# POOL adds the softmax probabilities of two heads in one operation

### Which function is being tuned?

```python
q, k = rope(hn @ Wq + bq), rope(hn @ Wk + bk)       # hn: normalized h, times gamma, plus beta
attn = softmax(where(tril, q @ k.T * dk ** -0.5, -inf))
x = layernorm(h + (attn @ (hn @ Wv + bv)) @ Wo + bo + h)
out = layernorm(x + (silu(x @ Wg) * (x @ Wu)) @ Wd)  # Wg, Wu, Wd: int32 / 127
```

### What was edited?

For each unit POOL used to issue two operations, one for each head, of up to 512 columns on 128 partitions; now it issues one over both heads, 2 x 512 columns. The semaphore `summed` counts units instead of heads, and all that wait on it are rescaled. In the former order the add of a head waited for the add two places before it on POOL; now it waits for the one just before it.

```diff
@@ POOL
-                    for a in range(2):
-                        sums = acc[:, blk % 2, a, q0:NB]
-                        probs = pt[:, u % SLOTS, a, q0:NB]
-                        if j == 0:
-                            last = nc.gpsimd.tensor_tensor(acc[:, 0, a, 0:P], probs[:, 0:P],
-                                                           ones_f[:, 0:1].broadcast_to([P, P]), ALU.mult)
-                            if a == 1:
-                                last.then_inc(summed, 1)
-                        elif j == 1:
-                            last = nc.gpsimd.tensor_tensor(sums, pt[:, (u - 1) % SLOTS, a, q0:NB], probs, ALU.add)
-                            if a == 1:
-                                last.then_inc(summed, 4 if blk > 0 else 3)
-                        else:
-                            pool.wait_ge(summed, it * (2 * NU) + (2 * u + a - 1))
-                            nc.gpsimd.tensor_tensor(sums, sums, probs, ALU.add).then_inc(summed, 1)
-
+                    sums, probs = acc[:, blk % 2, :, q0:NB], pt[:, u % SLOTS, :, q0:NB]
+                    if j == 0:
+                        nc.gpsimd.tensor_tensor(acc[:, 0, :, 0:P], probs[:, :, 0:P],
+                                                ones_f[:, 0:1].unsqueeze(1).broadcast_to([P, 2, P]), ALU.mult)
+                    elif j == 1:
+                        nc.gpsimd.tensor_tensor(sums, pt[:, (u - 1) % SLOTS, :, q0:NB], probs, ALU.add)\
+                          .then_inc(summed, 2)
+                    else:
+                        pool.wait_ge(summed, it * NU + u)
+                        nc.gpsimd.tensor_tensor(sums, sums, probs, ALU.add).then_inc(summed, 1)
@@ ScalarE, exp_unit
-                    act.wait_ge(summed, it * (2 * NU) + 2 * (u - SLOTS + 1))
+                    act.wait_ge(summed, it * NU + (u - SLOTS + 1))
@@ TensorE, sums
-                pe.wait_ge(summed, it * (2 * NU) + 2 * units_to(blk + 1))
+                pe.wait_ge(summed, it * NU + units_to(blk + 1))
```

### What does the profiler show before the change?

One profiled execution on the slowest core, in us unless ns is written; L12 is line 12 of the kernel. 1 busy time (PEld: TensorE's weight loads), 2 busy tenths in 40 slices (PEclk: granted clock), 3 DMA queues, 4 the chain that ended last, 5 costly groups with the idle time before them and its releaser, 6 DMA issues.

```text
span 2194.3 us, 38908 instructions
## 1 busy us (share of the span) xinstructions
PE 2071.4 (94%) x15488; PEld 1311.8 (60%) x15488; DVE 1547.7 (71%) x2181; ACT 915.0 (42%) x1262; POOL 1399.4 (64%) x1206
## 2 busy tenths in 40 slices
PE   6889999999999999899999999999999989899997
PEld 5555555555555555555555555555555545788986
DVE  6677767677778776767777777777777763666654
ACT  4534444444344444344444444443443444434432
POOL 2467777777787866587778787878787868000000
PEclk9999999999999999999999999999999999899999
DMA  6412121212111122122121212121212131222200
GB/s 207 141 35 63 39 64 39 64 40 63 35 49 44 52 64 63 57 60 68 44 59 43 60 43 60 44 59 30 55 29 59 25 121 54 70 99 75 98 10 29
DMA packets 116155, 132.25 MB, mean 60 GB/s; under 512 B 15249, under 2 KB 71185, under 8 KB 115729
## 3 DMA queue, kind: packets, MB, share of 16 engines
q1 hardware_dynamic: 115984, 129.92, 20.1%
HBM read 56.47 MB, written 39.85 MB: 44 GB/s over the span
## 4 chain that ended last, share of the span: by engine, by line
PE 65%; DVE 22%; DMA 4%; issue 4%; SPq 3%; ACT 1%; POOL 1%; ACTq 0%; DVEq 0%
PE o_ps L1256 14%; DVE mpart L872 8%; PE m_ps L1195 8%; PE s_ps L1216 5%; PE s_ps L1220 4%; PE s_ps L1222 4%; PE s_ps L1218 4%; DMA rot<-qr 4%; SPq L385 3%; PE x_ps L1150 3%; DVE qc L899 3%; PE x_ps L1238 2%; PE x_ps L1263 2%; PE x_ps L1152 2%; PE x_ps L1151 2%
## 5 line engine op out<-in xcount | busy, mean ns | idle before, releaser
L560 POOL TENSOR_TENSOR acc<-acc,pt 128x512 f32<-128x512 f32 (+3 forms) x1024 | 1197.7, 1202 | 206.2 <-ACT pt L614 205.9
L614 ACT ACTIVATE pt<-s_ps 128x1024 f32<-128x1024 f32 (+3 forms) x640 | 544.2, 895 | 687.8 <-PE s_ps L1222 332.3
L872 DVE TENSOR_REDUCE mpart<-m_ps 128x2 f32<-128x1024 f32 (+2 forms) x576 | 625.0, 1085 | 290.4 <-PE m_ps L1195 208.1
L1256 PE MATMUL o_ps<-pt,v 128*64 128x512 f32 (+3 forms) x2560 | 536.6, 540 | 0.0
L1195 PE MATMUL m_ps<-qk 64*128 64x512 f32 (+3 forms) x1280 | 287.9, 446 | 56.9 <-DVE mpart L872 51.4
L1195 PEld LDWEIGHTS m_ps<-qk 64*128 64x128 f32 x1280 | 120.4, 184 | 361.8 <-DVE mpart L872 212.5
L1256 PEld LDWEIGHTS o_ps<-pt,v 128*64 128x64 f32 x2560 | 158.9, 136 | 221.4 <-issue 201.3
L555 POOL TENSOR_TENSOR acc<-pt 128x512 f32<-128x512 f32 (+1 forms) x128 | 166.4, 1321 | 159.7 <-ACT pt L614 159.7
L1216 PE MATMUL s_ps<-qk 64*128 64x512 f32 (+3 forms) x1280 | 252.9, 391 | 0.0
L1222 PE MATMUL s_ps<-aux,ones_r 64*128 64x512 f32 (+3 forms) x1280 | 234.2, 362 | 0.0
L1220 PE MATMUL s_ps<-qk 64*128 64x512 f32 (+3 forms) x1280 | 234.1, 362 | 0.0
(11 more groups left out here) (168 smaller groups left out, 2886.2 us busy)
## 6 DMA issues: line engine op xcount, KB each, us to landing
rot<-qr SPq DMA_DIRECT2D x512, 64.0 KB, 2.0
attn<-o_sum SPq DMA_DIRECT2D x64, 256.0 KB, 2.3
o_raw<-attn SPq DMA_DIRECT2D x8, 2048.0 KB, 8.9
v<-v_far SPq DMA_DIRECT2D x16, 768.0 KB, 5.4
v_far<-v_part SPq DMA_DIRECT2D x48, 256.0 KB, 2.0
w_raw<-in_wqkv SPq DMA_DIRECT2D x34, 128.0 KB, 5.0
v_far<-v SPq DMA_DIRECT2D x16, 256.0 KB, 2.5
v<-v_far SPq DMA_DIRECT2D x16, 256.0 KB, 4.8
```

Source lines behind the costliest of these rows:

```text
L560: nc.gpsimd.tensor_tensor(sums, sums, probs, ALU.add).then_inc(summed, 1)
L614: nc.scalar.activation(pt[:, u % SLOTS, :, q0:NB], s_ps[:, two:two + 2, q0:NB], ACT.Exp, scale=SCALE)\
L872: nc.vector.tensor_reduce(dst, m_ps[:, :, 0:w], AX.X, ALU.max, negate=True).then_inc(maxed, 1)
L1256: last = nc.tensor.matmul(o_ps[rows, q0:NB], v[par][:, j, rows], pt[:, u % SLOTS, a, q0:NB], start=(j == 0), stop=(j == n - 1), skip_group ...
```

### How long did it take before?

| | |
|---|---|
| median of 3 runs | 2203.88 us (2197.83 to 2204.17) |
| the profiled execution, its own time | 2196.1 us |
| its span | 2194.3 us |
| mean granted TensorE clock | 0.987 |
| busy: TensorE matmul / VectorE / ScalarE / POOL | 2071.4 / 1547.7 / 915.0 / 1399.4 us (94 / 71 / 42 / 64%) |
| chain that ended last: PE / DVE / POOL | 65% / 22% / 1% |
| DVE L899, L906, L925 (512 columns): count, mean | 128, 1108 ns; 120, 1157 ns; 64, 893 ns |
| idle of ScalarE before exps, ended by POOL | 89.1 us in 31 waits |
| idle of the score weights (PEld L1216) ended by the exp | 4.9 us |

### What was predicted before the run?

The prediction took TensorE to bound the attention stage (94% of the span matmul). Late maxima of 13 to 28 us, less up to 5 us won, made 8 to 23 us slower: 2219 us, between 2201 and 2242.

### What happened to the run time?

The kernel now needs 3.6% more time.

The changed kernel takes 2283.67 us (median, 2278.92 to 2288.56) against 2201.57 us (2197.83 to 2204.17) of the kernel before: a ratio of 1.0363, 95% interval 1.0341 to 1.0385. It is 82 us slower, where 15 us were forecast, and above the range of 2201 to 2242 us. The lines after the POOL code stand six lines higher than before (L872 is now L866, L899 L893, L906 L900, L925 L919).

A forecast was written before the change was run, and what follows sets the result against it.

The forecast's parts named there:

- VectorE and POOL take turns by whole operations: Attention rotation: a VectorE subtraction took 1.67 us instead of 0.68, ending 0.54 us after the POOL add it met.
- One reading behind this step: Rotation: the POOL adds after the held-up subtraction are longer by about the subtraction's own time.
- Adds of twice the length double the stretch: Rotation additions and subtractions, and divisions: stretches of 0.43, 0.48 and 0.21 us about double, 126 us more on VectorE.
- 10 to 22% of it, 13 to 28 us, reaches TensorE: Late maxima at TensorE: VectorE holds 22% of the last chain, so 13 to 28 of its added 126 us arrive.
- POOL saves 60 to 120 us: 592 fewer POOL operations save 60 to 120 us busy time; up to 5 us returns through exps waiting for POOL.
- The way to the other side: Case for faster: VectorE idle absorbs waits, fewer POOL meetings, earlier slots win back 5 us; 2194 us, faster 0.13.

### Why was the prediction right in its direction and far too low in its size?

The main cause of the 82 us (2201.57 to 2283.67 us, ratio 1.0363, 1.0341 to 1.0385): POOL's adds are twice as long, and VectorE's operations that read two arrays of SBUF stand still until the add they meet is over, so TensorE waits for the row maxima behind them. Three runs show it. With all of the change kept but each unit's columns cut into two fused adds of 2 x 256, the time was 2204.16 us, equal to the kernel before within 0.2%; counting by units and waiting for the add just before, which that kernel keeps, cost nothing measurable. With the rotation's addition and subtraction replaced by reductions of one input (cosine part and rounded part left out), which POOL doesn't hold up, the kernel with the change took 2175.80 us and the one without it 2172.13 us: 3.7 us are left of 82.

Point by point:

- *VectorE and POOL take turns by whole operations, read from one subtraction of 1.67 us in the trace of before.* Right. After the change the longest additions and subtractions grew from 1.775 and 1.676 us to 2.878 and 2.793, while the least stayed at 0.68; with one input none of 248 took more than 0.689 us. The one subtraction was typical: in both kernels 166 of the 248 operations took longer than 0.78 us, and every one of them ended 0.545 to 0.556 us after a POOL operation. The Trainium skill says so too: "SBUF — State Buffer", in "SBUF: two separate sides", describes the pair of ports that the two engines share as locked for the whole of an instruction, and "Who interferes with whom" names two SBUF inputs as what makes a VectorE instruction contend with a POOL one that reads SBUF. This trace agrees with both (2.73 us beside an add, 0.68 without). One reading behind this step was off: the POOL add behind that subtraction was longer by 0.44 us (1.45 for 384 columns, which take 1.01 in the median), not by about the subtraction's own 0.68; nothing in the sum hangs on it.
- *Adds of twice the length double the stretch, 126 us more on VectorE.* Near, a little high. The addition went from 1.108 to 1.505 us in the mean, the subtraction from 1.157 to 1.491 and the division from 0.893 to 1.022: stretches 1.9, 1.7 and 1.6 times as long, 128 x 0.397 + 120 x 0.334 + 64 x 0.129 = 99 us. VectorE as a whole was 103 us busier.
- *10 to 22% of it, 13 to 28 us, reaches TensorE, by VectorE's 22% share of the chain that ended last.* This step failed, and it alone carries the miss. The kernel with the adds cut in two differs from the changed one by the length of an add, and so their number: 105.2 us of VectorE's busy time (1545.9 to 1651.1) and 79.5 us of time, 76%. In their profiled executions the span grows by 74.1 us, 70%; TensorE's wait for the maxima grows by 62.1 (51.1 to 113.2) and its matmuls' busy time by 11.7, at nearly the same granted clock (0.980 and 0.978). The chain agrees: VectorE's share went from 22% of 2194.3 us to 25% of 2278.1, some 87 us (the shares are whole per cents, 22 us each), and all other shares together hardly moved.
- *POOL saves 60 to 120 us, and up to 5 us of it come back where exps wait for POOL.* Nothing came back: the wait of TensorE's score weights for the exp went from 4.9 to 5.7 us. POOL's saving, 137 us of busy time and so a little over that, became idle time, since POOL was not what TensorE waited for.
- *The way to the other side: VectorE's idle time takes up the longer waits, and fewer POOL operations mean fewer meetings.* Idle time took up a quarter of the longer stretch (30% by the profiled spans). The meetings did not become fewer: 166 of the 248 operations were held up before and after, for 0.66 us each in the mean before and 1.22 after.

Why a share of busy time or of the chain could not say how much reaches TensorE is seen when the kernels are ordered by VectorE's busy time ("of one input": the operation replaced by a reduction):

| kernel | VectorE busy, us | time, us |
|---|---|---|
| before, addition and subtraction of one input | 1443.5 | 2172.13 |
| after, both of one input | 1446.2 | 2175.80 |
| after, subtraction of one input | 1514.8 | 2201.95 |
| after, each unit's columns cut in two adds | 1545.9 | 2204.16 |
| before | 1547.7 | 2203.45 |
| after, addition of one input | 1561.7 | 2219.36 |
| after | 1651.1 | 2283.67 |

The kernel before took 2201.57, 2203.45 and 2204.12 us beside the three groups of runs here, so differences of a few us mean nothing. The stretch that the kernel before already had cost 31 us for 104 us of VectorE (30%); the next 105 us cost 80 (76%). Row by row the price is not smooth either: from 1514.8 to 1547.7 us it is next to nothing, from 1547.7 to 1561.7 all of it. So no single share turns VectorE's busy time into time.

Small delays fell into idle time and long ones did not, and the traces show it where they happen. In one place, a subtraction was held up by 2.05 us, of which 0.85 us found idle time while TensorE stood still for the other 1.20. Over all 120 subtractions of each kernel, counting those behind which a wait of TensorE for the maxima ended within 2.5 us: in the kernel before no hold-up reached 1.1 us, and no wait followed. In the changed kernel 76 were held up by less than 1.1 us or not at all, again with no wait behind them; 44 were held up by more, and a wait followed 28 of these, 23.7 us in all. Behind additions that were held up the waits grew from 14.6 us to 42.9; there even before the change 17 of 72 were followed by one. These two sums are 52 of the 62 us by which the wait grew.

Why the subtraction alone gives back more (82 us) than the addition alone (64 us) is partly seen in the same count: with the subtraction replaced the waits behind held-up additions fell from 42.9 to 7.8 us as well, with the addition replaced those behind subtractions stayed at 23.4. What makes the additions meet POOL less badly then is not settled.

Still shorter adds don't help here: with four adds of 256 columns a unit VectorE's additions and subtractions were freed as expected (0.928 and 0.879 us in the mean), but POOL's busy time rose from 1399.4 to 1585.8 us, it came to hold 8% of the chain that ended last, TensorE waited 19.7 us for it, and the kernel took 2224.44 us (ratio 1.0096, 1.0078 to 1.0114).

### What carries over to other kernels?

An operation of an engine that is off the path can still be too long: where two engines hold each other up by whole operations, the length of the longest one sets the other's worst delay (adds of 0.73, 1.28 and 2.38 us held the worst subtraction up by 0.59, 1.00 and 2.12), so look for operations whose longest time is far above their least, and see whose operation ended just before they did. The price of a delay is not a share of busy time: small delays fall into idle time and the next ones don't, so compare the new delay in one stretch of the timeline with the idle time that stands behind it there. And fewer, larger operations pay only on an engine that somebody waits for.

### What did the runs show of the hardware?

- On POOL a float32 add over 2 x 256 columns (two stretches of a row) took as long as one over 512 adjacent columns, 1.282 us in the median in both kernels. One of 1024 elements took 2.378 us and one of 256 0.730 us: about 0.18 to 0.19 us an operation doesn't depend on the columns (2 x 1.282 - 2.378 = 0.186; 2 x 0.730 - 1.282 = 0.178). The adds of the kernel with each unit's columns cut in two, and of the one with four adds a unit (ns, least/median/longest):

```profile
L557 POOL TENSOR_TENSOR acc<-acc,pt x1024: 448/1282/2769, 94.7 to 1868.8; 128x512 f32<-128x512 f32 x112, 128x256 f32<-128x256 f32 x23, 128x128 f32<-128x128 f32 x20, 128x384 f32<-128x384 f32 x16
...
L558 POOL TENSOR_TENSOR acc<-acc,pt x2048: 312/730/2240, 94.6 to 1896.2; 128x256 f32<-128x256 f32 x123, 128x128 f32<-128x128 f32 x24, 128x64 f32<-128x64 f32 x23, 128x192 f32<-128x192 f32 x17
```

- A VectorE reduction over one element, 128x512 float32 from SBUF to SBUF, took 0.668 to 0.689 us with POOL busy for 56% of the span, as long as a two-input operation takes undisturbed (0.68). So the price of the second input was in the meetings alone.
- The hold-ups go both ways: with the rotation's addition and subtraction of one input, POOL's busy time in the kernel before fell from 1399.4 to 1311.1 us with the same 1206 instructions.
